# Queries, keys and rotary keys projected in two 64-row tiles of TensorE

## The diff under test

The halves r = 0, 1 of a chunk are its features 0 to 63 and 64 to 127 (four heads each). For each chunk and each half, one product with 64 rows gives queries, keys and rotary keys of that half, 3 x 64 = 192 columns; half 0 is written to one PSUM bank and half 1 to the other. The transposed values of chunk c go behind them in bank c. VectorE adds the rotary keys to the normed keys before they are transposed, and normalises each half with an instruction of its own. VectorE's transposition of the values now waits for ScalarE's squares. The orders of all five engines are written anew; four of their places are shown, and the rest of the lists is cut.

```diff
+HALF = 3 * P // 2
...
 SP_ORDER = """
-x.1-3 w.0-5 x.4 w.6-7 x.5 w.8 x.6 w.9 x.7 w.10-11 b2 w.12-47
+w.0 x.1-2 w.1 x.3 w.2-5 x.4 w.6 x.5 w.7 x.6-7 w.8-11 b2 w.12-47
...
 PE_ORDER = """
-patch.0.0-5 setup patch.1.0-1 setupv patch.1.2-5 hnt.0 patch.2.0-1 proj.0 patch.2.2 hnt.1 patch.2.3-4 proj.1
+patch.0.0-5 setup hnt.0 patch.1.0-1 setupv patch.1.2-5 patch.2.0 proj.0 patch.2.1-5 hnt.1 patch.3.0-2 proj.1 keys.0
...
 DVE_ORDER = """
-position resid.0 stats.0 norm.0 setupv setupw resid.1 stats.1 norm.1 values.0 sums.0 normqk.0 values.1 sums.1
-resid.2 keys.0 normqk.1 resid.3 softmax.0 stats.2-3 norm.2 resid.4 stats.4 norm.3 softmax.1 context.0 resid.5
-logits.0 x2.0 lo.2.0 context.1 logits.1 resid.6 x2t.0 x2.1 norm.4 route.0 conditions.0 lo.2.1 values.2 sums.2 x2t.1
+position resid.0 stats.0 norm.0 lo.0.0 setupv setupw lo.0.1 resid.1 stats.1 sums.0 norm.1 values.0 normqk.0 resid.2
+stats.2 sums.1 values.1 keys.0 normqk.1 softmax.0 lo.0.2 keys.1 lo.0.3 norm.2 resid.3-5 stats.3 softmax.1 context.0
...
@@ -220,6 +222,13 @@
         def side_bank(g):
             return bank[(1, 3, 5, 7, 5, 7, 5, 7)[g]]
+        def both_banks(g):
+            m = (0, 2, 4, 6, 4, 6, 4, 6)[g]
+            return psum[:, m:m + 2, :]
+        def products(g):
+            return both_banks(g)[:, :, 0:2 * HALF].rearrange("p r (c x) -> p r c x", c=NC_)
         def hnt_bank(g):
             return main_bank(g) if g < 4 else side_bank(g)
@@ -400,20 +409,21 @@
                     pe.wait_ge(residual_ready, g + 5)
                 elif g >= 4:
                     pe.wait_ge(x2tl_ready, g - 1)
                 for c in range(NC_):
-                    mm(main_bank(g)[:, c * 2 * P:(c + 1) * 2 * P], hnt[:, g % 4, c, :],
-                       wbd[:, 0:2, :].rearrange("p a b -> p (a b)"), True, True)
-                for c in range(NC_):
-                    r = mm(side_bank(g)[:, c * P:(c + 1) * P], wbd[:, 3, :], hnt[:, g % 4, c, :], True, True)
+                    for half, b in enumerate((main_bank(g), side_bank(g))):
+                        rows = slice(half * P // 2, (half + 1) * P // 2)
+                        mm(b[:, c * HALF:(c + 1) * HALF], hnt[rows, g % 4, c, :], wbd[rows, 0:3, rows], True, True)
+                for c, b in enumerate((main_bank(g), side_bank(g))):
+                    r = mm(b[:, 2 * HALF:], wbd[:, 3, :], hnt[:, g % 4, c, :], True, True)
                 r.then_inc(proj_done, 1)
             def keys(g):
                 pe.wait_ge(qk_ready, g + 1)
                 pe.wait_ge(vt_ready, g + 1)
                 for c in range(NC_):
-                    pe.matmul(keys_t(g)[:, c * P:(c + 1) * P], kbuf[:, g % 4, c * P:(c + 1) * P], ident,
-                              start=c == 0, stop=False, is_transpose=True, skip_group_check=True)
-                mm(keys_t(g), wbd[:, 2, :], hnt[:, g % 4, :, :].rearrange("p c t -> p (c t)"), False, True, False)
+                    pe.transpose(keys_t(g)[:, c * P:(c + 1) * P], kbuf[:, g % 4, c * P:(c + 1) * P], ident)
                 for c in range(NC_):
                     r = pe.transpose(main_bank(g)[:, c * P:(c + 1) * P], normed[:, g % 4, c * P:(c + 1) * P], ident)
                 r.then_inc(qkt_done, 1)
@@ -544,8 +554,7 @@
             def squares(g):
                 act.wait_ge(proj_done, g + 1)
-                act.activation(nk[:, g % 4, :, :].rearrange("p a (c f) -> p c a f", c=NC_),
-                               main_bank(g).rearrange("p (c a f) -> p c a f", c=NC_, a=2),
+                act.activation(nk[:, g % 4, :, :].rearrange("p r (c x) -> p r c x", c=NC_), products(g)[:, :, :, 0:P],
                                ACT.Square).then_inc(sq_ready, 1)
             def norms(g):
@@ -773,24 +782,29 @@
                                   AXX, ALU.add).then_inc(ssq_ready, 1)
             def values(g):
-                dve.wait_ge(proj_done, g + 1)
+                dve.wait_ge(sq_ready, g + 1)
                 if g >= 2:
                     dve.wait_ge(v_ready, g - 1)
-                dve.transpose(vt[:, g % 2, :, :], side_bank(g)[:, 0:D].rearrange("p (c t) -> p c t", c=NC_)).then_inc(vt_ready, 1)
+                dve.transpose(vt[:, g % 2, :, :], both_banks(g)[:, :, 2 * HALF:]).then_inc(vt_ready, 1)
             def norm_qk(g):
                 gg = g % 4
                 dve.wait_ge(rms_ready, g + 1)
                 link(dve.reciprocal(rinv[:, gg, :], rinv[:, gg, :]))
-                rb = rinv[:, gg, :].rearrange("p (a c h) -> p c a h", c=NC_, a=2).unsqueeze(4).to_broadcast(
-                    [P, NC_, 2, HC, HD])
-                qn = normed[:, gg, :].rearrange("p (c h d) -> p c h d", c=NC_, d=HD)
-                kn = kbuf[:, gg, :].rearrange("p (c h d) -> p c h d", c=NC_, d=HD)
-                ps = main_bank(g).rearrange("p (c a h d) -> p c a h d", c=NC_, a=2, d=HD)
-                dve.tensor_tensor(kn, ps[:, :, 1], rb[:, :, 1], ALU.mult).then_inc(kn_ready, 1)
-                dve.tensor_tensor(qn, ps[:, :, 0], rb[:, :, 0], ALU.mult)
+                rb = rinv[:, gg, :].rearrange("p (r c a h) -> p r a c h", r=2, c=NC_, a=2).unsqueeze(5).to_broadcast(
+                    [P, 2, 2, NC_, HC // 2, HD])
+                qn = normed[:, gg, :].rearrange("p (c r h d) -> p r c h d", c=NC_, r=2, d=HD)
+                kn = kbuf[:, gg, :].rearrange("p (c r h d) -> p r c h d", c=NC_, r=2, d=HD)
+                ps = products(g).rearrange("p r c (a h d) -> p r a c h d", a=3, d=HD)
+                for r in range(2):
+                    k = dve.tensor_tensor(kn[:, r], ps[:, r, 1], rb[:, r, 1], ALU.mult)
+                k.then_inc(kn_ready, 1)
+                for r in range(2):
+                    dve.tensor_tensor(qn[:, r], ps[:, r, 0], rb[:, r, 0], ALU.mult)
                 dve.wait_ge(kn_ready, g + 1)
-                dve.tensor_tensor(kbuf[:, gg, :], kbuf[:, gg, :], wqk, ALU.mult).then_inc(qk_ready, 1)
+                link(dve.tensor_tensor(kbuf[:, gg, :], kbuf[:, gg, :], wqk, ALU.mult))
+                k = kbuf[:, gg, :].rearrange("p (c r f) -> p c r f", c=NC_, r=2)
+                dve.tensor_tensor(k, k, products(g)[:, :, :, P:].rearrange("p r c f -> p c r f"), ALU.add).then_inc(qk_ready, 1)
             def keys(g):
                 dve.wait_ge(qkt_done, g + 1)
```

More of the change, by code:

```diff
@@ L48 @@
 FREE_FROM = 6
+HALF = 3 * P // 2
 ROUTES = [(0, 2), (2, 4), (4, 8)]
 SP_ORDER = """
-x.1-3 w.0-5 x.4 w.6-7 x.5 w.8 x.6 w.9 x.7 w.10-11 b2 w.12-47
+w.0 x.1-2 w.1 x.3 w.2-5 x.4 w.6 x.5 w.7 x.6-7 w.8-11 b2 w.12-47
 """
 PE_ORDER = """
-patch.0.0-5 setup patch.1.0-1 setupv patch.1.2-5 hnt.0 patch.2.0-1 proj.0 patch.2.2 hnt.1 patch.2.3-4 proj.1
-patch.2.5 patch.3.0 keys.0 patch.3.1-5 scores.0 patch.4.0 keys.1 patch.4.1-5 probs.0 patch.5.0 hnt.2 patch.5.1-3
-hnt.3 scores.1 context.0 patch.5.4-5 probs.1 patch.6.0-3 context.1 x2t.0 patch.6.4-5 patch.7.0-4 proj.2 x2t.1
@@ L60 @@
[L60 to L73, removed]
+patch.0.0-5 setup hnt.0 patch.1.0-1 setupv patch.1.2-5 patch.2.0 proj.0 patch.2.1-5 hnt.1 patch.3.0-2 proj.1 keys.0
+patch.3.3-5 patch.4.0-3 scores.0 patch.4.4-5 keys.1 patch.5.0-3 probs.0 patch.5.4-5 scores.1 hnt.2 context.0
@@ new lines @@
+patch.6.0-3 probs.1 patch.6.4-5 patch.7.0 context.1 hnt.3 proj.2 x2t.0 patch.7.1-5 x2t.1 proj.3 up.0.0-1 keys.2
+up.0.2-3 keys.3 scores.2 up.0.4-7 scores.3 down.0.0 probs.2 up.1.0 down.0.1 hnt.4 context.2 up.1.1 hnt.5 down.0.2
+probs.3 up.1.2 down.0.3 up.1.3 down.0.4 context.3 up.1.4 x2t.2 down.0.5 up.1.5 down.0.6 up.1.6 x2t.3 down.0.7 proj.4
+up.1.7 down.1.0 up.2.0 down.1.1 up.2.1 down.1.2 up.2.2 down.1.3 proj.5 keys.4 up.2.3 down.1.4 up.2.4 down.1.5 up.2.5
+down.1.6 scores.4 up.2.6 down.1.7 up.2.7 hnt.6 down.2.0 up.3.0 keys.5 down.2.1 probs.4 up.3.1 down.2.2 context.4
@@ new lines @@
+up.3.2 down.2.3 scores.5 up.3.3 hnt.7 down.2.4 x2t.4 up.3.4 down.2.5 probs.5 proj.6 up.3.5 context.5 down.2.6 up.3.6
+down.2.7 up.3.7 down.3.0 up.4.0 down.3.1 up.4.1 x2t.5 down.3.2 up.4.2 down.3.3 up.4.3 proj.7 down.3.4 up.4.4
+down.3.5 up.4.5 down.3.6 up.4.6 keys.6 down.3.7 up.4.7 keys.7 down.4.0 up.5.0 down.4.1 scores.6-7 up.5.1 down.4.2
+probs.6-7 up.5.2 down.4.3 context.6-7 up.5.3 down.4.4 up.5.4 down.4.5 up.5.5 down.4.6 x2t.6-7 up.5.6 down.4.7 up.5.7
+down.5.0 up.6.0 down.5.1 up.6.1 down.5.2 up.6.2 down.5.3 up.6.3 down.5.4 up.6.4 down.5.5 up.6.5 down.5.6 up.6.6
@@ L74 @@
+down.5.7 up.6.7 down.6.0 up.7.0 down.6.1 up.7.1 down.6.2 up.7.2 down.6.3 up.7.3 down.6.4 up.7.4 down.6.5 up.7.5
+down.6.6 up.7.6 down.6.7 up.7.7 down.7.0 up.8.0 down.7.1 up.8.1 down.7.2 up.8.2 down.7.3 up.8.3 down.7.4 up.8.4
+down.7.5 up.8.5 down.7.6 up.8.6 down.7.7 up.8.7 down.8.0 up.9.0 down.8.1 up.9.1 down.8.2 up.9.2 down.8.3 up.9.3
+down.8.4 up.9.4 down.8.5 up.9.5 down.8.6 up.9.6 down.8.7 up.9.7 down.9.0-7
 """
 ACT_ORDER = """
-hi.0.0-2 hnt.0 squares.0 hnt.1 root.0 squares.1 hi.0.3 hi.1.0 root.1 queries.0 values.1 hi.1.1-2 exp.0 queries.1
@@ L77 @@
[L77 to L85, removed]
+hi.0.0 hnt.0 hi.0.1 squares.0 root.0 hi.0.2-3 hnt.1 hi.1.0-1 squares.1 hi.1.2 queries.0 root.1 hi.1.3 exp.0
```

(32 more changed lines are left out.)

## The computation

```python
xh = x.reshape(b, t, H, HD).transpose(0, 2, 1, 3)
q_c = einsum(einsum(xh, W_DQ), W_UQ)
q_c_norm = _rms_norm(q_c, q_norm_w)
q_r = einsum(q_c_norm, W_QR)
q = concatenate([q_c_norm, q_r], axis=-1)
kv = einsum(einsum(xh, W_DKV), W_UKV)
k_c, v_c = (kv[..., :HD], kv[..., HD:])
k_c_norm = _rms_norm(k_c, k_norm_w)
k_r = einsum(xh, W_KR)
k = concatenate([k_c_norm, k_r], axis=-1)
scores = einsum(q, k) * scale
```

## Baseline

| | before |
|---|---|
| time, median of 3 | 256.09 us (255.43 to 256.12) |
| the profiled execution, its own time | 255.61 us |
| its span | 253.8 us |
| TensorE matmul busy | 243.0 us (96%) |
| VectorE busy | 163.8 us (65%) |
| ScalarE busy | 148.1 us (58%) |
| GpSimd busy | 85.7 us (34%) |
| granted TensorE clock | full in all 40 slices |
| share of TensorE in the chain that ended last | 87% |

### One profiled run, no edit

The page is one execution under the profiler, slowest core; times in us unless marked ns, Lnnn a source line. Parts: engine busy times, 40 slices in busy tenths (PEclk is TensorE's granted clock), DMA queues, the critical chain, the costliest instruction groups (busy, mean ns, idle before and its releaser), DMA issues.

```text
span 253.8 us, 5248 instructions
## 1 busy us (share of the span) xinstructions
PE 243.0 (96%) x2040; PEld 219.0 (86%) x2040; DVE 163.8 (65%) x385; ACT 148.1 (58%) x296; POOL 85.7 (34%) x92
## 2 busy tenths in 40 slices
PE   2989998999999999999999999999999999999995
PEld 1768876999999999888888989988998899889995
DVE  0359979999897648998738869959224522922421
ACT  2046986987588985668694545444547454745400
POOL 3278633966123416776501100005004990000000
PEclk9999999999999999999999999999999999999999
DMA  7995822124000031260510000002200450000011
GB/s 230 391 305 174 262 94 61 66 88 123 3 3 0 11 119 41 85 203 7 167 39 3 4 0 0 4 0 82 86 0 13 155 165 0 0 3 0 0 45 41
DMA packets 13208, 19.50 MB, mean 77 GB/s; under 512 B 1136, under 2 KB 8448, under 8 KB 13184
## 3 DMA queue, kind: packets, MB, share of 16 engines
q1 hardware_dynamic: 13184, 19.17, 23.3%
HBM read 18.12 MB, written 1.05 MB: 76 GB/s over the span
## 4 chain that ended last, share of the span: by engine, by line
PE 87%; DMA 3%; DVE 3%; SPq 2%; POOL 2%; ACT 1%; issue 1%; POOLq 0%; DVEq 0%; ACTq 0%
PE psum L353 84%; DMA raw<-w 3%; POOL w1l L695 2%; ACT w1h L607 1%; PE psum L392 1%; SPq L306 1%; PE psum L440 1%; PE psum L418 1%; PE psum L414 1%; PE psum L458 1%; DVE nk L764 0%; DVE w1l L872 0%; DVE x2t_l L833 0%; POOL rstd L666 0%; ACT ps L588 0%
## 5 line engine op out<-in xcount | busy, mean ns | idle before, releaser
L617 ACT ACTIVATE hid_h<-psum,keep_sb 128x512 fp32r<-128x512 f32 (+1 forms) x80 | 48.5, 606 | 64.2 <-PE psum L353 59.2
L877 DVE TENSOR_TENSOR hid_l<-hid,hid_h 128x512 fp32r<-128x512 f32 (+1 forms) x80 | 50.0, 637 | 51.1 <-ACT hid L618 50.9
L353 PE MATMUL psum<-w2h,hid_h 128*128 128x256 f32 x256 | 73.3, 286 | 0.0
L353 PE MATMUL psum<-w2h,hid_l 128*128 128x256 f32 x256 | 72.4, 283 | 0.0
L353 PE MATMUL psum<-w2l,hid_h 128*128 128x256 f32 x256 | 72.4, 283 | 0.0
L353 PE MATMUL psum<-x2t_h,w1h 128*128 128x512 f32 (+1 forms) x160 | 57.3, 358 | 1.2 <-DVE x2t_l L833 1.2
L353 PE MATMUL psum<-x2t_l,w1h 128*128 128x512 f32 (+1 forms) x160 | 56.0, 350 | 0.0
L353 PE MATMUL psum<-x2t_h,w1l 128*128 128x512 f32 (+1 forms) x160 | 55.5, 347 | 0.0
L353 PEld LDWEIGHTS psum<-w2h,hid_h 128*128 128x128 f32 x256 | 48.9, 191 | 2.4
L353 PEld LDWEIGHTS psum<-w2l,hid_h 128*128 128x128 f32 x256 | 48.9, 191 | 1.7
L353 PEld LDWEIGHTS psum<-w2h,hid_l 128*128 128x128 f32 x256 | 48.9, 191 | 0.0
(11 more groups left out here) (88 smaller groups left out, 288.1 us busy)
## 6 DMA issues: line engine op xcount, KB each, us to landing
raw<-w SPq DMA_DIRECT2D x48, 256.0 KB, 2.9
xt<-x_t SPq DMA_DIRECT2D x8, 384.0 KB, 5.2
out<-acc SPq DMA_DIRECT2D x8, 128.0 KB, 2.1
wtok_sb<-wtok_t SPq DMA_DIRECT2D x2, 384.0 KB, 4.2
b_sb<-b_rows SPq DMA_DIRECT2D x1, 512.0 KB, 3.9
keep_sb<-keep SPq DMA_DIRECT2D x1, 490.5 KB, 6.2
acc<-setup SPq DMA_DIRECT2D x1, 416.0 KB, 6.2
hid<-setup SPq DMA_DIRECT2D x1, 128.0 KB, 6.1
```

What stands on the lines that cost most here:

```text
L353: return pe.matmul(o, a, b, start=first, stop=last, skip_group_check=not group)
L617: act.activation(hid_h[:, fc, 0:width], ps, ACT.Relu, bias=b1)
L877: dve.tensor_tensor(hid_l[:, fc, 0:width], hid[:, k % HR, 0:width], hid_h[:, fc, 0:width].bitcast(F32), ALU.subtract).then_inc(hidl_ready, 1)
```

## Forecast, written ahead of the run

The prediction took TensorE to bound the kernel from about 44 us on. From 256.1 us it took 5.2 us spared, added 1.2 us for tiling changes and 0.2 us for VectorE, giving 252.3 us, range 249.0 to 256.3.

## On the chip

New time over old: 1.0171, so slower.

| | before | after |
|---|---|---|
| time, median | 256.04 us (255.43 to 256.12, 4 runs) | 260.13 us (259.63 to 261.23, 4 runs) |
| ratio, 95% interval | | 1.0171 (1.0152 to 1.0189) |
| span of the profiled execution | 253.8 us | 259.4 us |
| mean granted TensorE clock of the four runs | 1.00 in the profiled one | 0.986, 0.993, 1.000, 0.993 |
| TensorE idle by named waits, profiled execution | 8.2 us | 11.7 us |

The kernel became 1.7% slower. The profiled execution of after is the slowest of its four, with the lowest clock. The one at full clock took 259.63 us, so the clock is only a part of the loss.

A forecast was written before the change was run, and what follows sets the result against it.

The forecast's parts named there:

- TensorE bounds the kernel from 44 us on: Attention stretches from about 44 us: TensorE busy all 24.90 and 75.00 us, so time spared there comes off the end.
- TensorE is spared 0.65 us a group, less 0.15 us for the change of tiling: 4 us in all: Projections and rotary keys: 1.29 - 0.64 us a group, 5.2 us for eight, less 1.2 us for changes of tiling.
- VectorE's 0.55 us a group is hidden but for 0.2 us: Chain from projection to keys: addition about 0.35 us, cut multiplications some 0.2 us more; mostly hidden, 0.2 us charged in all.
- Four weight splits moved ahead relieve VectorE: New orders take four weight splits out of VectorE's busy stretches and put them before, hiding most of its added 0.55 us.
- The way to the other side: Half-row tiles run one after another, 1.28 us for queries and keys; nothing spared, tiling costs 1.2 us: 257.6 us; slower 0.12.

## Review

### Why the prediction was wrong

The prediction was 252.3 us, 249.0 to 256.3 us, faster with 0.80. Measured were 260.13 us. The main cause of the 4.1 us by which the kernel became slower is the new order of the work, which alone costs 3.0 us: with the old code in the new orders the kernel took 259.01 us. The new code in the old orders took 257.58 us, 1.5 us more than before. In that code the main cost is the added instruction of VectorE, 1.9 to 2.2 us, which takes back most of the 2.7 us that TensorE is spared.

- **TensorE bounds the kernel from 44 us on.** Right for the kernel before: no idle time in 100 us. It was the wrong reading for the change. The prediction said itself that the time comes off the end unless another engine becomes late, and VectorE, busy 22.47 of 24.90 us already, became late. Work taken off TensorE becomes idle time when the next input is not earlier too: between 38 and 60 us TensorE was idle 1.18 us before, and 2.26 us with the new code in the old orders.
- **TensorE is spared 0.65 us a group, less 0.15 us for the change of tiling: 4 us in all.** The mechanism was right and the size too large: 0.34 us a group, 2.7 us. The two halves do overlap, as four products of 192 columns one after another would take 1.28 us and took 0.85 us; but side by side in full they would take 0.64 us. The values behind them take 0.55 instead of 0.44 us. So the tiling costs 0.21 + 0.11 = 0.3 us a group, not 0.15 us. The 0.15 us came from the products of the scores, whose 0.65 us is a row's duration; from their start to the next product's it is 0.58 us, which is that 0.15 us over a perfect quarter. The slower product behind the tiles was not in it. The Trainium skill, "TensorEngine Tiling (Array Packing)", section "Key Properties", says that changing the tiling mode drains the engine; the longer values product agrees with it.
- **VectorE's 0.55 us a group is hidden but for 0.2 us.** This step failed most plainly. With the addition left out, the changed code took 1.9 us less in the old orders (255.65 against 257.58 us) and 2.2 us less in the new ones (257.91 against 260.13 us). The addition alone was ten times the whole term.
- **Four weight splits moved ahead relieve VectorE.** This failed outright, and it is the step behind the main cause: the new orders were priced at nothing and cost 2.5 to 3.0 us. The move was read as a count of splits per stretch, not as a place in a queue, and nothing was charged for the splits that GpSimd took over in exchange. Two of VectorE's stood behind group 0's softmax and held the buffers that the next weights load into. ScalarE then waited for those weights ahead of the probabilities of group 1, and TensorE idled for 1.69 us. With the two splits ahead of the softmax, that wait vanished, and the kernel took 259.13 instead of 260.13 us. GpSimd's splits now lie beside attention: between 38 and 60 us, VectorE's instructions are 3.8 us longer than the median of their kind with the old code in the new orders, and 0.5 us in the kernel before, and TensorE idles 3.92 instead of 1.18 us.
- **The way to the other side.** It was taken to be half-row tiles that run one after another, 257.6 us. They overlap; the time ended above even that through the orders, which the prediction did not price as a risk.
- **Not seen: the transposition's wait for the squares.** With this wait alone the kernel before took 256.60 instead of 255.96 us, 0.6 us.
- **Not seen: the clock.** After waits of 1.69 and 2.31 us TensorE's granted clock fell from 2.4 to 1.2 GHz for 3.4 us each time. One run of the changed kernel without it still took 259.63 us, so by this one run about 0.5 us of the median is its doing.

An account in the old orders: 256.1 - 2.7 (TensorE) + 1.9 (addition) + 0.6 (wait) = 255.9 us, and 257.58 us were measured. The missing 1.7 us lie in the rest of the new code, such as the four half-width multiplications (0.13 us more a group), and were not isolated. Without the addition, TensorE's named waits for VectorE still add up to 3.6 us, against 2.6 us in the kernel before; a part of that is the transposition's wait, counted already. The new orders add 2.5 us (3.0 us with the old code). In the changed kernel about 1.0 us of this is the late splits; with the old code TensorE did not wait for them. The rest lies in the stretch from 38 to 60 us. The traces point there to VectorE instructions lengthened beside GpSimd's splits, but no run shows their price: with four of GpSimd's splits moved behind its work for group 3, the kernel gained only 0.1 us, and VectorE's instructions of the stretch were no shorter in all (3.8 us over their median, 3.2 us without the move). So the exact share of each order stays open. Moving the keys of group 3 later on TensorE made it 3.0 us worse.

### What to carry to other kernels

An engine that is never idle is not by itself the only limit. Before crediting work taken off it, follow one group through the other engines and see whether anything that it waits for comes earlier; here 2.7 us were taken off TensorE, and one 0.42 us instruction per group on a 90% busy VectorE took back 1.9 us of them. A change that also rewrites the order of work is two changes: the old code in the new order and the new code in the old order take two runs and split them. In a fixed order, look at what stands ahead of each piece that frees a buffer, and at what each engine runs beside the chain that the busiest engine waits for.

### What the runs showed of the hardware

**VectorE held by GpSimd.** VectorE instructions with two inputs in SBUF took up to 1.1 us longer (1.52 against 0.44 us) when they began while GpSimd ran a two-input SBUF subtraction of 1.3 to 1.4 us. Ones that read PSUM did not (0.49 us for a pair of multiplications, with the same neighbour), and neither did batch-norm statistics with their one input in SBUF (0.43 us). Beside GpSimd's casts of the weights it was less: 0.83 to 0.85 us instead of 0.42 us in the kernel before. The Trainium skill, "SBUF — State Buffer", section "Who interferes with whom", describes a port pair that VectorE and GpSimd share and that one of them holds for a whole instruction; the traces agree. What the hold costs depends on what stands behind the held instruction: taken from one, it gave 1.1 us at TensorE's next wait, and 0.1 us at the end of the kernel.

**The clock.** In the changed kernel, TensorE waited 2.31 us, to 53.05 us. Its `up` products of 256 columns, otherwise 0.12 us apart, then ran 0.21 us apart (start us, us):

```profile
53.05 0.44 PE L426 MATMUL psum<-keep_sb,nk 128*128 128x128 f32 x2 [2.31 <-DVE nk L807]
...
54.97 0.41 PE L362 MATMUL psum<-x2t_l,w1h 128*128 128x256 f32 x1
55.18 0.41 PE L362 MATMUL psum<-x2t_h,w1l 128*128 128x256 f32 x1
...
57.60 0.28 PE L362 MATMUL psum<-x2t_h,w1l 128*128 128x256 f32 x1
57.72 0.28 PE L362 MATMUL psum<-x2t_h,w1h 128*128 128x256 f32 x1
```

That is nearly half speed. The granted clock is 0.50 of full, the 1.2 GHz level, from 53.98 to 57.39 us. The fall came 0.9 us after TensorE had resumed (1.7 us after the wait of 1.69 us), and not in every run of the same kernel: with the two splits moved ahead two runs of four had it, and the profiled one, with a wait of 2.29 us, did not. Waits of 1.4 and 1.2 us in the kernel before, and one of 1.56 us with the old code in the new orders, brought none in their profiled executions. With the keys of group 3 moved later, two runs at a mean clock of 0.98 took 263.49 and 264.06 us, and two at full clock 260.48 and 260.79 us.
